# Normalizing x ahead of the step that turns it, in a fused cross-attention and block-sparse layer

**Trace summary.** How to read it: one execution, slowest core, us unless ns; L and a number is a source line. 1 busy time by engine, 2 the same in 40 slices (tenths; PEclk the granted TensorE clock), 3 DMA queues, 4 the chain that set the end, 5 groups by cost and what they waited for, 6 DMA issues and landing times.

```text
span 1083.8 us, 15751 instructions
## 1 busy us (share of the span) xinstructions
PE 1060.4 (98%) x5824; PEld 899.6 (83%) x5824; DVE 788.2 (73%) x1351; ACT 536.8 (50%) x1036; POOL 242.0 (22%) x197
## 2 busy tenths in 40 slices
PE   6999999999999999999999999999999999999798
PEld 5888888888888888888888888888888888887687
DVE  6787766677666776779967776667767776579993
ACT  5654645464444645556663554446454453545510
POOL 3350504022130503123161220305030040401100
PEclk9999999999999999999999999999999999999999
DMA  6520302011020303121441110202011020201122
GB/s 223 176 78 2 107 2 86 2 62 44 10 77 0 106 0 105 39 72 40 175 166 39 38 70 10 77 0 88 19 48 39 29 77 0 99 1 39 40 97 97
DMA packets 45687, 67.17 MB, mean 62 GB/s; under 512 B 4048, under 2 KB 17872, under 8 KB 45648
## 3 DMA queue, kind: packets, MB, share of 16 engines
q1 hardware_dynamic: 45648, 66.64, 18.3%
HBM read 60.34 MB, written 6.29 MB: 61 GB/s over the span
## 4 chain that ended last, share of the span: by engine, by line
PE 88%; DVE 9%; ACT 1%; issue 1%; DMA 0%; SPq 0%; DVEq 0%; ACTq 0%
PE ps L935 77%; PE ps L987 5%; PE ps L998 4%; PE ps L946 1%; DVE stats L676 1%; DVE scoresT L736 1%; DVE acc L797 1%; DVE x_stage L702 1%; DVE probs L769 0%; DVE probs L743 0%; DVE scoresT L775 0%; DVE row_max L745 0%; DVE row_sum L759 0%; DVE xT_lo L659 0%; DMA x_stage<-x 0%
## 5 line engine op out<-in xcount | busy, mean ns | idle before, releaser
L333 POOL TENSOR_TENSOR wo_lo<-wo_stage,wo_hi 128x512 fp32r<-128x512 f32 x64 | 80.8, 1298 | 617.2 <-ACT wo_hi L429 617.2
L935 PE MATMUL ps<-xT_hi,wq_hi 128*128 128x512 f32 x512 | 202.8, 396 | 1.6 <-DVE k_both L660 1.6
L935 PE MATMUL ps<-wo_hi,o_hi 128*128 128x512 f32 x512 | 200.4, 391 | 0.7 <-DVE o_lo L660 0.7
L935 PE MATMUL ps<-wo_lo,o_hi 128*128 128x512 f32 x512 | 199.6, 390 | 0.0
L935 PE MATMUL ps<-xT_lo,wq_hi 128*128 128x512 f32 x512 | 199.5, 390 | 0.0
L935 PE MATMUL ps<-wo_hi,o_lo 128*128 128x512 f32 x512 | 199.3, 389 | 0.0
L935 PE MATMUL ps<-xT_hi,wq_lo 128*128 128x512 f32 x512 | 199.2, 389 | 0.0
L660 DVE SCALAR_TENSOR_TENSOR q_lo<-ps,bias_now,q_hi 128x512 fp32r<-128x512 f32 x128 | 93.6, 747 | 91.5 <-ACT q_hi L429 91.5
L736 DVE TENSOR_TENSOR scoresT<-ps,scoresT 64x512 f32<-64x512 f32 x128 | 88.0, 688 | 85.5 <-ACT scoresT L429 82.9
L429 ACT ACTIVATE q_hi<-ps,bias_now 128x512 fp32r<-128x512 f32 x128 | 85.6, 688 | 88.4 <-PE ps L935 86.8
L935 PEld LDWEIGHTS ps<-xT_hi,wq_hi 128*128 128x128 f32 x512 | 96.1, 188 | 25.1 <-DVE k_both L660 2.0
(11 more groups left out here) (102 smaller groups left out, 2001.8 us busy)
## 6 DMA issues: line engine op xcount, KB each, us to landing
wo_stage<-wo SPq DMA_DIRECT2D x16, 1024.0 KB, 5.3
wq_stage<-wq SPq DMA_DIRECT2D x15, 1024.0 KB, 5.4
scoresT<-wkv SPq DMA_DIRECT2D x16, 256.0 KB, 2.7
probs<-wkv SPq DMA_DIRECT2D x8, 512.0 KB, 3.3
acc<-x SPq DMA_DIRECT2D x4, 1024.0 KB, 5.4
x_stage<-x SPq DMA_DIRECT2D x3, 1024.0 KB, 5.4
wo_stage<-ctxT SPq DMA_DIRECT2D x8, 256.0 KB, 5.4
ctx_stage<-ctxT SPq DMA_DIRECT2D x8, 256.0 KB, 3.7
```

The costliest lines, as they stand in the source:

```text
L333: return nc.gpsimd.tensor_tensor(lo, stage, f32(hi), ALU.subtract)
L935: mm = nc.tensor.matmul(o, a, b, start=(3 * n + i == 0), stop=(3 * n + i == last))
```

**Starting point.**

| what | value |
|---|---|
| median of 3 runs | 1085.36 us |
| the profiled execution | 1085.74 us |
| its span in the profile | 1083.8 us |
| TensorE busy | 1060.4 us (98%) |
| VectorE busy | 788.2 us (73%) |
| ScalarE busy | 536.8 us (50%) |
| TensorE busy in 1000 to 1020 us | 17.50 us |
| TensorE busy in 1020 to 1040 us, granted clock | 16.62 us, 0.91 |
| 12 matmuls of one 128x512 product | 2.73 us |
| 24 matmuls of L998 in nearly all steps | 1.62 us |
| 16 transposes of one `turn_x` | 1.9 us |
| a load of 1024 KB, issue to landing | 5.4 us |
| `norm_stats` (L676 to L683) | 3.0 us |
| one `normed` (L691 to L702) | 2.9 us |

**Task.**

```python
def reference(x, ctx_4096, Wq, bq, Wkv, bkv, Wo, bo, W, mask):
    x = x + xattn(_layernorm(x), ctx_4096, ...)
    x = x + einsum('bsh,oh->bso', _layernorm(x), W * mask)
    return x
# xattn: 32 query heads, 8 key/value heads of 128; q = (x @ Wq + bq), k, v = split(kv @ Wkv + bkv)
#        softmax(q k^T / sqrt(128)) v over 64 keys of each of 32 sequences, then @ Wo + bo
# x, ctx: (32, 64, 512), float32
```

**Modification.**

- SyncE: the load of the third group of x (`load_x(2)`) is issued in the start-up, behind `load_acc(1)` and ahead of the weights of group 1. It stood behind the loop of the first half.
- `norm_stats` of the refilled group is two steps ahead of the step that turns it, `normed` one step ahead (`stats_of`, `norm_of`, `root_of`).
- The product of mask and weights is made in two halves, and ScalarE copies each half as it comes.
- In the last step the statistics of group 5 stand behind the low parts of the last probabilities, and turning and projecting out are interleaved otherwise; the last tile of the output is made, added and stored in two halves.
- The first products of the kernel run hi*hi first, then the low parts.
- `turn_x` of a refill waits for one value tile before its first half and for the other before its second.

```diff
@@ sync
             load_acc(1)
+            load_x(2)
...
                 load_wo(p * 2 + 1, 0)
-            load_x(2)
...
-                for j in range(NT):
+                for j in range(NT if r < 7 else NT - 1):
...
+            for e in range(2):
+                sp.wait_ge(f_added, 4 * NT + e)
+                sp.dma_start(out_groups[FFN_ORDER[3], :, NT - 1, half_row(e)],
+                             rest(7)[:, NT - 1, half_row(e)]).then_inc(stored, 16)
@@ scalar, step
-                if turning:
-                    roots(refill)
+                if root_of is not None:
+                    roots(root_of)
+                if next_qkv:
+                    q01_hi_part(G + 1)
                 if next_kv:
-                    q01_hi_part(G + 1)
                     q23_hi_part(G + 1)
...
-                if next_qkv and not next_kv:
-                    q01_hi_part(G + 1)
-                if turning:
-                    xT_hi_parts(refill)
-                if next_qkv and not next_kv:
+                if refill == 2 * HALVES:
                     q23_hi_part(G + 1)
-                if next_kv:
-                    bias_part(G + 1)
-                swap_max(S + 1)
+                    xT_hi_parts(refill, (0, 1))
+                    swap_max(S + 1)
+                    xT_hi_parts(refill, (2, 3))
+                else:
+                    if turning:
+                        xT_hi_parts(refill)
+                    if next_kv:
+                        bias_part(G + 1)
+                    swap_max(S + 1)
@@ vector, step
-                if turning and n == 0:
-                    norm_stats(refill)
...
-                if turning and n == 1:
-                    norm_stats(refill)
+                if refill == 3:
+                    norm_stats(3)
                 q_lo_part(S + 1, 2)
                 o_lo_parts(S, G)
                 q_lo_part(S + 1, 3)
-                if turning:
-                    normed(refill)
-                if turning and refill == 2 * HALVES:
+                if stats_of is not None:
+                    norm_stats(stats_of)
+                if norm_of is not None:
+                    normed(norm_of)
+                if refill == 2 * HALVES:
                     dve.wait_ge(ffn_loaded, 32)
-                    nc.vector.tensor_tensor(wq_stage[:, :, :], wq_stage[:, :, :], mask_stage, ALU.mult).then_inc(ffn_masked, 1)
+                    for e in range(2):
+                        nc.vector.tensor_tensor(wq_stage[:, :, half_row(e)], wq_stage[:, :, half_row(e)],
+                                                mask_stage[:, :, half_row(e)], ALU.mult).then_inc(ffn_masked, 1)
...
-                    xT_lo_parts(refill)
+                    xT_lo_parts(refill, (0, 1) if refill == 2 * HALVES else range(NT))
                 shift(S + 1)
                 y_sum(S, half, n, 0)
+                if refill == 2 * HALVES:
+                    xT_lo_parts(refill, (2, 3))
@@ vector, last_step
-                norm_stats(5)
                 pT_lo_part(S, 0)
                 pT_lo_part(S, 1)
-                normed(5)
-                ffn_sums(4, (0, 1))
+                norm_stats(5)
                 o_lo_parts(S, 2 * NKV - 1)
+                ffn_sums(4, (0, 1))
+                normed(5)
                 ffn_sums(4, (2, 3))
...
@@ vector, the second half of the program
-                step(p0 + 3, half, 0)
-                step(p0 + 3, half, 1)
+                step(p0 + 3, half, 0, stats_of=2 * half + 2)
+                step(p0 + 3, half, 1, norm_of=2 * half + 2)
                 step(p0 + 3, half, 2, refill=2 * half + 2)
                 if half == 0:
-                    step(p0 + 3, half, 3, refill=2 * half + 3)
+                    step(p0 + 3, half, 3, refill=3, norm_of=3)
@@ tensor, step
                     if c == 3:
-                        pe.wait_ge(v_ready, values + 2)
+                        pe.wait_ge(v_ready, values + 1)
                     pe.wait_ge(scores_out, S * 4 + 6)
                     turn_x(refill, tiles=(0, 1))
                     project_out(S, True, (first + 1,))
+                    if c == 3:
+                        pe.wait_ge(v_ready, values + 2)
@@ tensor, last_step
                 ffn(4, (3,))
+                project_out(S, False, (0, 1))
                 turn_x(5, tiles=(0, 1))
-                project_out(S, False)
+                project_out(S, False, (2,))
                 turn_x(5, tiles=(2, 3))
+                project_out(S, False, (3,))
...
-                ffn(7)
+                ffn(7, (0, 1, 2))
+                pe.wait_ge(f_added, 3 * NT)
+                t = slice((place(7) * NT + NT - 1) * P, (place(7) * NT + NT) * P)
+                for e in range(2):
+                    product(bank(B_LAST[e])[:, half_row(e)],
+                            [((xT_hi[:, k, t], xT_lo[:, k, t]), (wq_hi[:, k, half_row(e)], wq_lo[:, k, half_row(e)]))
+                             for k in range(KT)]).then_inc(f_mm, 1)
```

More of the change, by code:

```diff
@@ L123, in xattn_ffn @@
         B_O = B_Y = [6, 7, 4, 5]
-        B_F = [1, 2, 0, 3]
+        B_F, B_LAST = [1, 2, 0, 3], [3, 6]
         B_X = [[6, 7, 4, 5], [6, 7, 2, 0], [2, 3, 0, 1], [2, 3, 0, 1], [2, 3, 0, 1], B_F, [6, 7, 4, 5], [6, 7, 4, 5]]
@@ L130, in xattn_ffn @@
         q01_loaded, q01_hi_done, q01_ready = sem("q01_loaded"), sem("q01_hi_done"), sem("q01_ready")
+        q0_ready = sem("q0_ready")
         wq_loaded, q23_hi_done, q23_ready = sem("wq_loaded"), sem("q23_hi_done"), sem("q23_ready")
@@ L205, in place, with half_row @@
             return r % 2
+        def half_row(e):
+            return slice(e * (D // 2), (e + 1) * (D // 2))
         def ctx_staged(r, k):
@@ L322, in _ @@
                     sp.dma_start(wo_stage[:, :, :], out_groups[FFN_ORDER[2]]).then_inc(rest_loaded, 16)
-            sp.wait_ge(stored, 16 * 4 * NT)
+            for e in range(2):
+                sp.wait_ge(f_added, 4 * NT + e)
+                sp.dma_start(out_groups[FFN_ORDER[3], :, NT - 1, half_row(e)],
+                             rest(7)[:, NT - 1, half_row(e)]).then_inc(stored, 16)
+            sp.wait_ge(stored, 16 * (4 * NT + 1))
         @block.gpsimd
@@ L449, in q23_hi_part @@
                 if isinstance(G, int) and G == 2 * NKV:
-                    act.wait_ge(ffn_masked, 1)
+                    act.wait_ge(ffn_masked, 2)
                 else:
@@ L542, in o_hi_parts, with step @@
                          bank(B_O[i]).rearrange("p (x l) -> p x l", l=L), v_bias[:, :]).then_inc(o_hi_done, 1)
-            def step(pair, c, refill=None, new_ctx=None):
+            def step(pair, c, refill=None, new_ctx=None, root_of=None):
                 S, G, n = pair * 4 + c, pair * 2 + c // 2, c % 2
@@ L602, in last_step @@
                 pT_hi_part(S, 1)
+                o_hi_parts(S)
                 roots(5)
-                o_hi_parts(S)
-                xT_hi_parts(5, (0, 1))
+                xT_hi_parts(5)
                 roots(6)
-                xT_hi_parts(5, (2, 3))
+                xT_hi_parts(6)
                 roots(7)
-                xT_hi_parts(6)
                 xT_hi_parts(7)
@@ L647, in _ @@
                 step(p0 + 3, 0)
-                step(p0 + 3, 1, new_ctx=2 if half == 0 else None)
+                step(p0 + 3, 1, new_ctx=2 if half == 0 else None, root_of=2 * half + 2)
                 step(p0 + 3, 2, refill=2 * half + 2)
                 if half == 0:
-                    step(p0 + 3, 3, refill=2 * half + 3, new_ctx=3)
+                    step(p0 + 3, 3, refill=3, new_ctx=3, root_of=3)
             last_step(HALVES * STEPS - 1)
@@ L797, in y_sum, with step @@
                 nc.vector.tensor_tensor(acc[:, t, :], bank(B_Y[j]), acc[:, t, :], ALU.add).then_inc(y_left, 1)
-            def step(pair, half, c, refill=None):
+            def step(pair, half, c, refill=None, stats_of=None, norm_of=None):
                 S, G, n = pair * 4 + c, pair * 2 + c // 2, c % 2
                 turning = refill is not None
-                if turning and n == 0:
-                    norm_stats(refill)
                 k_lo_part(S + 1)
@@ L853, in last_step @@
             def last_step(S):
-                norm_stats(5)
                 pT_lo_part(S, 0)
                 pT_lo_part(S, 1)
+                norm_stats(5)
+                o_lo_parts(S, 2 * NKV - 1)
+                ffn_sums(4, (0, 1))
                 normed(5)
-                ffn_sums(4, (0, 1))
-                o_lo_parts(S, 2 * NKV - 1)
                 ffn_sums(4, (2, 3))
+                y_sum(S, HALVES - 1, 1, 0)
+                y_sum(S, HALVES - 1, 1, 1)
                 xT_lo_parts(5, (0, 1))
                 norm_stats(6)
-                y_sum(S, HALVES - 1, 1, 0)
+                y_sum(S, HALVES - 1, 1, 2)
+                xT_lo_parts(5, (2, 3))
                 normed(6)
-                for j in range(1, NT):
-                    y_sum(S, HALVES - 1, 1, j)
-                xT_lo_parts(5, (2, 3))
+                y_sum(S, HALVES - 1, 1, 3)
```

(53 more changed lines are left out.)

**Predicted.** TensorE, busy 98% of the span, bounds the kernel, so only its idle time can be won: about 10 us won, less some 2.4 us for the moved load and at most 0.5 us for statistics, net about 7: 1078.2 us, range 1075.2 to 1081.8.

**After the run.** The edit saved 0.65% of the run time.

| | before | after |
|---|---|---|
| median of 5 runs | 1085.68 us (1085.35 to 1086.95) | 1079.13 us (1076.57 to 1080.34) |
| ratio, 95% interval | | 0.9935 [0.9923, 0.9946] |
| span in the profile | 1083.8 us | 1077.3 us |
| TensorE busy | 1060.4 us | 1059.7 us |

The account below looks back on a forecast made before the run.

Parts of the forecast that it names:

- Waits in the turning steps: Steps refilling x: keys' low parts win 1.6 us, scores about 0.9, masked layer's low weights 1.8, values about 1.
- The last step: Before the last low probabilities: the 3.4 us wait goes, and 1.2 us of clock loss behind it.
- The end: Last tile of the output, made in halves: about 0.3 us won.
- The first products: Start of the kernel: reordering gives nothing, as TensorE runs there without a gap.
- The moved load: Step 0: 1 MB ahead of group 1's weights takes 4 to 5 us; with 1.6 slack TensorE loses some 2.4 us.
- the forecast's way to 1088 us: Late load stalls the first step 8 us and its clock falls; last step's new order brings 4 us waits; slower: 0.02.
- the moved work fits its gap: Earlier step: the moved statistics fit VectorE's gap of about 2.8 us before the scores, costing at most 0.5 us.

**Why the prediction was right, and where it missed.**

The forecast was 1078.2 us, about 10 us won and 3 lost; 1079.13 us was measured, so the change makes the kernel 6.55 us (0.65%) faster. The main cause is that work of VectorE that stood between TensorE and its operands in the turning steps and in the last step now stands where TensorE doesn't wait for it: the end of the kernel, from the attention of step 29 on, is 8.65 us shorter in the trace. Of this, 3.9 us were lost again when statistics and normalization of x were put back into the step that turns x, and 1.7 us when the last statistics were put back ahead of the last low probabilities. The rest is read from the trace and was not varied alone. A load moved into the start-up takes 3.9 us of it back; with that load put later the kernel took 1075.24 us.

**Waits in the turning steps.** The forecast counted 1.6 us for the keys' low parts, 0.9 of 1.0 us for the scores, 1.8 us for the masked layer's low weights and 1 of 1.5 us for the values. These waits went whole, with two of 0.36 us for the outputs' low parts that the forecast left out; new ones of 1.45, 0.58, 0.33 and 0.17 us came elsewhere (below). With statistics and normalization put back into the turning step the waits for the keys' (2 x 0.8 us) and outputs' low parts (0.7 us in sum) returned, and the stretch from step 29's attention to the last attention took 3.9 us longer. The wait for the values stayed away even so, and so it was not the normalization ahead that removed it.

**The last step.** The forecast said that the 3.4 us wait for the last low probabilities and about 1.2 us of clock loss go, by the statistics behind them and by a softmax that starts earlier. The last attention now follows without a gap, its 24 matmuls take 1.62 instead of 2.93 us. With the statistics put back ahead of the low probabilities the wait was 1.7 us, and the matmuls behind it kept their pace (1.70 us): the earlier softmax removed the other half of the wait, and the clock loss with it. What the clock gives back is more than forecast. Behind the old wait the 24 matmuls and the 12 after them lost 1.6 us in the trace of before, and 2.9 us in the two other traces that have this wait (the 12 took 4.31 and 4.37 us instead of 2.73).

**The end.** The halved last tile was to give 0.3 us. From TensorE's last product to the end of the span it is 2.54 us instead of 3.14: 0.6 us. The last addition takes 0.42 instead of 0.69 us, and the last store is of 128 KB, which lands in 1.7 us where one of 256 KB took 2.0.

**The first products.** Said to give nothing. Alone on the kernel before they gave 1085.71 against 1085.87 us, which shows no gain and doesn't exclude one of 0.87 us. The 0.85 us by which the changed kernel's trace leads at 19 us go with the moment at which TensorE's pace doubled, and this moment moves between executions: two other kernels with the new order of the first products reached the same point at 19.67 and 19.76 us, hardly ahead of the old one's 19.87.

**The moved load, mis-sized.** The forecast had the mechanism (the megabyte ahead of the keys' weights, ScalarE in program order behind them) and nearly the wait, 2.4 us against 2.12 measured. Two errors cancel in that: it took a delay of 4 to 5 us less 1.6 us of slack, but with the load moved alone ScalarE came to the keys' weights 3.2 us later (56.04 against 52.88 us) and TensorE waited 2.12 us, so the slack was 1.0 us. And the sum left out what follows such a wait: the 16 score matmuls behind it took 3.51 instead of 1.92 us at a mean granted clock of 0.72. A falling clock stood only in the forecast's way to 1088 us. The term is 3.9 us. Moved alone, the load made the kernel before 3.5 us slower (1089.26 against 1085.75 us); put later in the changed kernel, it gave 3.89 us back. The profile had a warning: before, the matmuls behind the 3.4 us wait had lost 1.3 us the same way, and the forecast used this where a wait goes and not where one comes. The Trainium skill, in "DMA: Bandwidth & Descriptors", section "Queues, rings and completion order", has a queue's descriptors consumed in ring order on each DMA engine; the trace agrees, as the keys' weights landed only at 55.2 us, though issued 0.9 us earlier than before.

**The step that failed: the moved work fits its gap.** The forecast weighed only the statistics in their new step ("at most 0.5 us") and not the normalization in the step behind it. The statistics fit: in their new step the scores are added at 437.63 us, against 434.63 before, which is the 3.0 us by which the changed kernel is behind there. In the middle of the kernel the normalization in the next step holds up the scores. VectorE in the kernel before, in that step, had 2.83 us free:

```profile
465.62 1.41 DVE L736 TENSOR_TENSOR scoresT<-ps,scoresT 64x512 f32<-64x512 f32 x2 [2.83 <-ACT scoresT L429]
```

VectorE of the changed kernel:

```profile
466.96 0.16 DVE L705 TENSOR_TENSOR square<-square,var 128x4 f32<-128x4 f32 x1
467.16 1.28 DVE L707 TENSOR_SCALAR square<-square 128x4 f32<-128x4 f32 x1
468.47 1.22 DVE L709 TENSOR_TENSOR rstd<-guess,square 128x4 f32<-128x4 f32 x1
469.72 1.92 DVE L712 TENSOR_SCALAR x_stage<-x_stage,moments,rstd 128x512 f32<-128x512 f32 x4
471.55 1.40 DVE L746 TENSOR_TENSOR scoresT<-ps,scoresT 64x512 f32<-64x512 f32 x2
```

GpSimd of the same kernel meanwhile, and what TensorE then waited for:

```profile
467.12 2.55 POOL L384 TENSOR_TENSOR cT_lo<-ctx_stage,cT_hi 128x512 fp32r<-128x512 f32 x2 [7.51 <-ACT cT_hi L437]
```

```profile
473.10 0.47 PE L956 MATMUL ps<-wo_hi,o_hi 128*128 128x512 f32 x1 [1.45 <-DVE scoresT L746]
495.02 0.50 PE L956 MATMUL ps<-wo_hi,o_hi 128*128 128x512 f32 x1 [0.58 <-POOL wo_lo L341]
```

The normalization needs a table load and a root on ScalarE first and begins at 466.55 us; two of its operations on 4 columns take 1.28 and 1.22 us instead of 0.16; the scores are added from 471.55 us, 2.9 us later than in the kernel before (465.62 us, which is 468.6 us with the 3.0 us that the changed kernel is behind). TensorE waits 1.45 us for them. By the rows of another step, the two slow operations decide this. In step 29, at the end, the same code runs while GpSimd is idle:

```profile
971.83 0.17 DVE L707 TENSOR_SCALAR square<-square 128x4 f32<-128x4 f32 x1
972.03 0.16 DVE L709 TENSOR_TENSOR rstd<-guess,square 128x4 f32<-128x4 f32 x1
974.06 1.40 DVE L746 TENSOR_TENSOR scoresT<-ps,scoresT 64x512 f32<-64x512 f32 x2
```

There the scores are added only 0.8 us late (before at 971.13 us, and the changed kernel is 2.15 us behind), and TensorE doesn't wait for them. In the middle the softmax behind the scores is late too, so ScalarE comes late to the high part of the output weights, GpSimd to the low part, and TensorE waits another 0.58 us. Here 2.9 us of waits went (0.80 + 0.36 + 0.24 + 1.51) and 2.0 us came, and the middle, from the attention of step 13 to that of step 16, is 0.84 us shorter than before. With the normalization put back into the turning step, neither of the two new waits is there and the middle is 0.9 us shorter. At the end of the kernel the same move costs only a wait of 0.33 us for the low part of the output weights.

Summed, in us: forecast +10.2 and -2.9; measured in the trace about +11.7 (1.6 + 0.7 + 1.0 + 1.6 + 1.5 + 3.4 + 1.3 + 0.6, where the fourth is 1.75 less a new wait of 0.17), -6.3 (3.9 + 1.45 + 0.58 + 0.33) and 0.9 from the start, together 6.3 of the 6.5 us between the spans. The gains were taken 1.5 us too small and the costs 3.4 us too small, and the start of this one trace was 0.9 us early. These errors partly cancel, and it is luck of this kind that the total came out within 1 us.

**What to carry to other kernels.**

When work is moved off a path, cost it again where it goes: the gap there must hold the whole chain (table load, root, the small operations), not only the large instructions, and where another engine is busy at that moment the small operations can cost 2 us more, as they did here. A prefetch issued "early because the queue is free" goes ahead of whatever the same queue issues next; look at the slack of that next load, and put the prefetch behind it if its own consumer is hundreds of us away. And a new TensorE wait of 2 us can cost nearly twice its length (3.9 us for one of 2.1 here), when the clock falls behind it.

**What the runs showed of the hardware.**

- **The clock behind a wait.** Behind waits of 2.12, 2.12 and 2.17 us (in step 0 of the changed kernel, of the kernel before with only the load moved, and of the changed kernel with the last statistics put back first) the granted clock from 60 to 66 us was 0.72, and 16 score matmuls took 3.51, 2.81 and 3.65 us instead of 1.92. Behind the wait of 3.38 us in the last step of before it was 0.64 from 1026 to 1030 us, and 24 matmuls took 2.93 us instead of 1.62. Behind waits of 1.74, 1.75 and 1.86 us it stayed at 1.00, and at most 0.3 us was lost. The loss may not come in every execution: of the changed kernel's five executions four had a mean clock of 0.998 and took 1078.55 to 1080.34 us, and one had 1.000 and took 1076.57 us, though no trace of that one was kept. Behind one and the same wait of 3.4 us the next 12 matmuls of 128x512 took 3.06 us in one trace and 4.37 and 4.31 us in two others, all three with the same last step, so how long the pace stays low differs from one execution to another.
- **The pace at the start.** In the kernel before the first 128x512 matmuls start 0.43 us apart, and from about 14.9 us on 0.23 us apart. In the changed kernel the switch came at about 13.8 us. In the five kernels with the new order of the first products the 24 first products ended between 18.73 and 19.76 us, though TensorE had begun to turn x at 9.60 to 10.05 us in all of them. The view of stretches shows a granted clock of 1.00 throughout this time, so in the start-up the spacing has to be read and not that column. The Trainium skill says in "TensorE: Matmul & The Clock Gate", section "Part 1: The HAM clock gate", that the number of slow matmuls at the start varies from run to run; the traces agree.
- **VectorE beside GpSimd.** Operations on 128x4 elements take 0.16 to 0.18 us when GpSimd is idle, and took 1.28 and 1.22 us while GpSimd subtracted (467.12 to 469.67 us); in the kernel before, the addition for the variance took 1.24 us at 485.32 us, beside GpSimd's 483.99 to 489.03 us. The same two lines of the changed kernel took 0.17 and 0.16 us in step 29, where GpSimd was idle, and in the kernel before an operation of this kind that began at 493.85 us, beside GpSimd's of 492.16 to 494.70 us, took 0.87 us and so ended with it. No run changed GpSimd's work alone, so that GpSimd causes it is an inference. The Trainium skill, "SBUF — State Buffer", section "Who interferes with whom", has an exclusive lock on a pair of ports that the two engines share; the durations agree with it, as 1.28, 1.22 and 1.24 us are about one GpSimd instruction each (1.27 us).
